# Written orders around the first norms, the gates and the last slots of a two-layer transformer kernel, y's stores on another queue, and no multiplications of the identity at the beginning

**Profile.** One profiled execution on the slowest core, in us unless ns is written; L12 is line 12 of the kernel. 1 busy time (PEld: TensorE's weight loads), 2 busy tenths in 40 slices (PEclk: granted clock), 3 DMA queues, 4 the chain that ended last, 5 costly groups with the idle time before them and its releaser, 6 DMA issues.

```text
span 2926.6 us, 52481 instructions; the slowest of 8 cores (2897.6 to 2926.6 us)
## 1 busy us (share of the span) xinstructions
PE 2845.1 (97%) x17548; PEld 1486.4 (51%) x17548; DVE 1597.2 (55%) x3889; ACT 872.7 (30%) x1489; POOL 436.8 (15%) x670
## 2 busy tenths in 40 slices
PE   6899999999999999998999899999999999999998
PEld 5445555555555555555664544455555555555554
DVE  5764545454555545376777665454545555554533
ACT  4122222222222222345663411222222222222232
POOL 2321111111111100210201041111111111111010
PEclk8999999999999999999999988999999999999999
DMA  7243333332323221530212043332323232322034
GB/s 214 70 140 102 87 93 96 87 94 80 94 79 88 84 76 40 148 102 18 71 30 80 12 117 93 96 92 87 99 83 93 83 89 77 94 81 86 32 92 144
DMA packets 147811, 257.74 MB, mean 88 GB/s; under 512 B 12896, under 2 KB 66656, under 8 KB 139360
## 3 DMA queue, kind: packets, MB, share of 16 engines
q1 hardware_dynamic: 134096, 174.14, 21.2%
q10 hardware_dynamic: 13456, 80.26, 8.4%
HBM read 245.44 MB, written 8.91 MB: 87 GB/s over the span
## 4 chain that ended last, share of the span: by engine, by line
PE 91%; DVE 4%; issue 2%; ACT 1%; DMA 1%; SPq 1%; DVEq 0%; POOL 0%; ACTq 0%; POOLq 0%
PE psp L634 74%; PE ctx L634 8%; PE psb L634 8%; DMA ARN<-fk_t 1%; DVE ARN L1426 1%; ACT QH L1112 1%; DVE U L1328 1%; PE psp L705 0%; PE ctx L647 0%; SPq L526 0%; DVE VACC L1267 0%; DVE VH L1341 0%; ACT L1068 0%; DVE VACC L1160 0%; DVE X L1292 0%
## 5 line engine op out<-in xcount | busy, mean ns | idle before, releaser
L1292 DVE SCALAR_TENSOR_TENSOR X<-psp,LNS,X 128x512 f32<-128x512 f32 x512 | 382.9, 749 | 674.4 <-PE psp L634 673.7
L1048 ACT ACTIVATE CTXH<-psb 128x512 bf16<-128x512 f32 x512 | 306.7, 599 | 864.2 <-PE psb L634 863.6
L1048 ACT ACTIVATE EXPT<-psb 128x512 bf16<-128x512 f32 x512 | 305.4, 597 | 838.7 <-PE psb L634 837.9
L634 PE MATMUL psp<-WA,XN 128*128 128x512 bf16 (+1 forms) x2048 | 423.7, 357 | 5.5 <-DVE VACC L1267 5.5
L634 PE MATMUL psp<-WB,ARN 128*128 128x512 bf16 x1792 | 419.6, 380 | 3.3 <-DVE X L1292 2.2
L1267 DVE SCALAR_TENSOR_TENSOR VACC<-psp,GTM,VACC 128x128 f32<-128x128 f32 x1536 | 420.1, 342 | 3.0 <-DVE VACC L1267 2.4
L634 PE MATMUL psp<-ARN 128*128 128x512 bf16 x1536 | 370.0, 385 | 1.4 <-DVE X L1292 1.4
L1264 DVE TENSOR_SCALAR VACC<-psp,GTM 128x128 f32<-128x128 f32 x512 | 173.8, 347 | 326.1 <-PE psp L634 314.8
L634 PE MATMUL psp<-WB,XN 128*128 128x512 bf16 x1280 | 311.3, 390 | 0.0
L634 PE MATMUL psp<-ARN,XN 128*128 128x512 bf16 x1280 | 300.3, 381 | 7.0 <-DVE VACC L1267 7.0
L634 PEld LDWEIGHTS psp<-WA,XN 128*128 128x128 bf16 x2048 | 200.7, 99 | 179.0 <-issue 28.0
(11 more groups left out here) (149 smaller groups left out, 2599.2 us busy)
## 6 DMA issues: line engine op xcount, KB each, us to landing
STG<-fo SPq DMA_DIRECT2D x256, 256.0 KB, 2.9
ARN<-gsc ACTq DMA_DIRECT2D x64, 1024.0 KB, 6.3
STG<-fv SPq DMA_DIRECT2D x246, 256.0 KB, 3.0
y<-X ACTq DMA_DIRECT2D x16, 512.0 KB, 7.0
STG<-fq_t SPq DMA_DIRECT2D x30, 256.0 KB, 2.9
STG<-fk_t SPq DMA_DIRECT2D x30, 256.0 KB, 3.3
X<-x SPq DMA_DIRECT2D x8, 512.0 KB, 16.9
X<-x ACTq DMA_DIRECT2D x8, 512.0 KB, 17.4
```

Of the source, the lines that this page charges most:

```text
L634: return pe.e.matmul(out, lhsT, rhs, start=start, stop=stop, skip_group_check=True)
L1048: S.es.on(act.e.activation(ES(r), BS[r % 2], AF.Exp, scale=SCALE_FFN))
L1292: S.o_ev.on(v.scalar_tensor_tensor(x, PSB[BANK["o", n, j]], RDEN(n)[:, j // 2:j // 2 + 1], x, ALU.mult, ALU.add))
```

**Old kernel.**

| what | value |
|---|---|
| time, median of 3 runs | 2904.46 us (2902.44 to 3063.37) |
| the profiled execution: time, span of its slowest core (7) | 2928.16 us, 2926.6 us |
| spans of all cores in it | 2897.6 to 2926.6 us; cores 0 to 5 up to 2901.8 |
| mean granted TensorE clock, cores 0 to 5; cores 6 and 7 | 0.990 to 0.992; 0.982 and 0.980 of full speed |
| busy on core 7: TensorE, VectorE, ScalarE, GpSimd | 97%, 55%, 30%, 15% |
| core 7, 0 to 20 us: TensorE busy; its clock | 12.68 us; 0.99 |
| core 7, 20 to 40 us | 11.51 us; 0.59 |
| core 7, 40 to 60 us | 14.66 us; 0.84 |
| core 7, 80 to 120 us, two stretches of 20 us | 15.96 and 15.62 us; 1.00 and 0.83 |
| core 7, 1680 to 1700 us (slot 0 of the second block) | 14.69 us; 0.83 |
| core 7, 1700 to 1850 us | its clock is 0.81 or 0.82 |
| core 0, 1700 to 1720 us | its clock is 1.00 |
| core 7, 2900 us to the end: TensorE busy; data moved | 19.30 us of 27; 311 GB/s |

**Task.**

```python
x = x + 0.5 * ffn(layernorm(x), ...)
x = x + attn(layernorm(x), ...)
x = x + 0.5 * ffn(layernorm(x), ...)

# ffn: 8 heads, 8 experts each, the best 2 of them used
gate_v = get_sel_gate(x, sel_v_w, rs)   # sigmoid, top 2 of 8, each divided by their sum
gate_o = get_sel_gate(x, sel_o_w, rs)
q = einsum('bsd,hpd->bhsp', x, q_w); k = einsum('bsd,hpd->bhsp', x, k_w)
xv = einsum('bsd,hedp->bshep', x, v_w)
v = einsum('bshep,bshe->bhsp', xv, gate_v)
att = softmax(einsum('bhqp,bhkp->bhqk', q, k) / sqrt(128))
ctx = einsum('bhqk,bhkp->bqhp', att, v)
out = einsum('bshep,hepd->bsd', ctx[:, :, :, None, :] * gate_o[..., None], o_w)
```

**Patch.**

- TensorE's 180 products of the identity with itself, which ran before anything else, are gone.
- In the first norm the order of TensorE's transposes, logits and first head's products is written down, and so is ScalarE's order of normalizing and evicting in both feed-forward blocks; the logits' eviction is parted from that of the queries and keys. VectorE's order in both norms is a new one, and in the second block TensorE's groups stand one tile later.
- ScalarE calls the exponential once on a small tile before slot 0.
- In slot 0 the value gates of the later 8 tiles are no longer made by VectorE in one go: VectorE keeps the two maxima and the weight, and GpSimd does the comparing, masking and multiplying (128x512 each), in a chain with the output gates' masking.
- In the last slots and at the handover to the middle block, the fourth quarter of the gated context is made some steps later than the other three. The statistics of the middle norm's first tiles stand some steps earlier.
- y's stores are issued by SyncE, each when its tile is done, and the last tile's in two halves.

The diff, cut to its core; what is left out gives the bank numbers a block index, since the two blocks now differ in their order:

```diff
+START_PE = ("t0 t1 t2 t3 t4 S0 t5 t6 t7 S1 t8 t9 t10 t11 k0 q0 k1 q1 t12 S2 t13 k2 "
+            "t14 q2 t15 S3 k3 q3").split()
+START_ACT = {
+    0: ("d0 n0 n1 n2 n3 d1 n4 n5 S0 n6 n7 d2 n8 n9 S1 n10 n11 K0 Q0 d3 K1 n12 n13 Q1 n14 S2 n15 g0 K2 Q2 "
+        "S3 g1 K3 Q3").split(),
+    1: ("d0 n0 n1 n2 n3 d1 n4 n5 n6 S0 n7 K0 d2 n8 Q0 n9 n10 n11 S1 d3 K1 n12 Q1 n13 n14 S2 n15 K2 g0 Q2 "
+        "S3 g1 K3 Q3").split(),
+}
+
 NORM_AHEAD = {
-    NSL - 2: ((7, "s0"), (9, "s1"), (11, "s2"), (13, "s3"), (15, "v0")),
-    NSL - 1: ((3, "h0"), (5, "s4"), (7, "s5"), (8, "t0"), (9, "p0"), (9, "s6"), (10, "t1"), (11, "p1"),
+    NSL - 2: ((5, "s0"), (6, "s1"), (8, "s2"), (10, "s3"), (11, "v0")),
+    NSL - 1: ((0, "h0"), (5, "s4"), (7, "s5"), (8, "t0"), (9, "p0"), (9, "s6"), (10, "t1"), (11, "p1"),
               (11, "s7"), (12, "t2"), (12, "v1"), (13, "p2"), (14, "t3"), (15, "p3")),
 }
 
...
-            if t2 in (0, 1, 4):
-                placed.append((t2, ("gate", ("om1", "v", "om2")[t2 // 2 + t2 % 2])))
+            if t2 in (0, 2, 4):
+                placed.append((t2, ("gate", ("first", "value", "output")[t2 // 2])))
...
+        if not ahead:
+            placed.append((4, ("ctl", n - 1)))
...
     yield ("ctx", NSL - 1)
     for j in range(6, 8):
         yield ("o", NSL - 2, j)
+    yield ("ctl", NSL - 1)
     for j in range(8):
         yield ("o", NSL - 1, j)
...
-    0: ("s0 s1 s2 s3 v0 s4 h0 s5 p0 s6 p1 s7 v1 p2 p3 h1 s8 p4 s9 s10 p5 s11 v2 p6 p7 h2 s12 p8 s13 p9 "
-        "s14 s15 v3 p10 p11 h3 p12 p13 p14 p15").split(),
-    2: ("a4 s0 a5 s1 a6 s2 a7 s3 v0 s4 h0 a8 s5 p0 a9 s6 p1 a10 s7 v1 p2 a11 h1 s8 p3 a12 s9 p4 a13 s10 p5 "
-        "a14 s11 v2 p6 a15 h2 s12 p7 s13 p8 s14 p9 s15 v3 p10 h3 p11 p12 p13 p14 p15").split(),
+    0: ("s0 s1 s2 s3 v0 s4 h0 s5 p0 s6 p1 s7 v1 p2 p3 h1 s8 s9 p4 p5 s10 p6 s11 v2 p7 h2 s12 s13 p8 s14 p9 "
+        "s15 v3 p10 h3 p11 p12 p13 p14 p15").split(),
+    2: ("s0 a4 s1 s2 a5 s3 v0 a6 h0 s4 a7 s5 a8 p0 s6 a9 p1 s7 v1 a10 p2 h1 a11 p3 s8 s9 a12 p4 s10 a13 p5 "
+        "s11 v2 a14 p6 h2 a15 p7 s12 s13 p8 s14 p9 s15 v3 p10 h3 p11 p12 p13 p14 p15").split(),
 }
 
...
-HAND_DVE = ("h1 o5 c o6 o7 s8 O0 g0 s9 O1 s10 O2 s11 v2 O3 k0 p4 O4 s12 k1 p5 O5 h2 s13 p6 O6 s14 p7 O7 "
+HAND_DVE = ("h1 o5 c o6 o7 d s8 O0 g0 s9 O1 s10 O2 s11 v2 O3 k0 p4 O4 s12 k1 p5 O5 h2 s13 p6 O6 s14 p7 O7 "
...
+        VM = [SC2[:, j * 64:(j + 1) * 64] for j in range(3)]
+        VGP = U1[:, 512:1024].rearrange("p (g e) -> p g e", e=8)
+        VGM = GSCR[:, 0:512].rearrange("p (g e) -> p g e", e=8)
+        VGE = GSCR[:, 512:1024].rearrange("p (g e) -> p g e", e=8)
+
         def spread8(m):
-            return m.rearrange("p (g o) -> p g o", o=1).to_broadcast([128, 128, 8])
+            return m.rearrange("p (g o) -> p g o", o=1).to_broadcast([128, m.shape[1], 8])
 
...
+            for i in range(NT - 1):
+                sp.wait_ge(S.o_ev, FHQ(1, H - 1, i // 4) * 8 + (i % 4) * 2 + 2)
+                S.y_out.on(sp.e.dma_start(y.ap()[:, i * D:(i + 1) * D], X[:, i * D:(i + 1) * D]))
+            for dh in range(2):
+                half = slice((NT - 1) * D + dh * 512, (NT - 1) * D + (dh + 1) * 512)
+                sp.wait_ge(S.o_ev, FHQ(1, H - 1, 3) * 8 + 7 + dh)
+                S.y_out.on(sp.e.dma_start(y.ap()[:, half], X[:, half]))
+            sp.wait_ge(S.y_out, NT + 1)
...
+            def mask_values(f):
+                gp.wait_ge(S.g_m1, f * 2 + 2)
+                gp.wait_ge(S.vgate, f * 2 + 1)
+                S.v_eq.on(gp.e.tensor_tensor(VGM, VGP, spread8(VM[0]), ALU.subtract))
+                gp.wait_ge(S.v_eq, f + 1)
+                n = S.v_mk.on(gp.e.tensor_scalar(VGM, VGM, 0.0, None, ALU.is_lt))
+                gp.wait_ge(S.v_mk, n)
+                S.v_mk.on(gp.e.tensor_tensor(VGM, VGM, VGP, ALU.mult))
+
+            def later_value_gates(f):
+                gp.wait_ge(S.g_m2, f * 2 + 2)
+                S.v_ge.on(gp.e.tensor_tensor(VGE, VGP, spread8(VM[1]), ALU.subtract))
+                gp.wait_ge(S.v_ge, f + 1)
+                n = S.v_gp.on(gp.e.tensor_scalar(VGE, VGE, 0.0, None, ALU.is_ge))
+                gp.wait_ge(S.v_gp, n)
+                n = S.v_gp.on(gp.e.tensor_tensor(VGE, VGE, VGP, ALU.mult))
+                gp.wait_ge(S.v_gp, n)
+                gp.wait_ge(S.v_w, f * 4 + 4)
+                S.vgate.on(gp.e.tensor_tensor(GTM[:, 512:1024].rearrange("p (g e) -> p g e", e=8), VGE,
+                                              spread8(VM[2]), ALU.mult))
+
...
-                        if n == 0 and t2 == 2:
+                        if n == 0 and t2 == 1:
+                            mask_values(f)
                             mask_largest(f)
+                            later_value_gates(f)
...
-            def warm_up():
-                pe.wait_ge(S.ident_in, 1)
-                for _ in range(180):
-                    mm(PSB[5][:, 0:128], IDT[:, :], IDT[:, :], True, True)
...
+            def start():
+                for step in START_PE:
+                    kind, k = step[0], int(step[1:] or 0)
+                    if kind == "t":
+                        norm_tile(0, k)
+                    elif kind == "S":
+                        select_gates(0, k)
+                    else:
+                        head_group(0, "qk".index(kind), 0, k)
+
             def ffn(f):
-                for i in range(NT):
-                    if f == 1 and i < 8:
-                        output_tile(i + 8)
-                    norm_tile(2 * f, i)
-                    if i >= 4 and i % 4 < 3:
-                        group(f, prologue_groups(i // 4 - 1)[i % 4])
-                for g in prologue_groups(3) + lead_groups():
+                if f == 0:
+                    start()
+                else:
+                    for i in range(NT):
+                        if i < 8:
+                            output_tile(i + 8)
+                        norm_tile(2, i)
+                        if i >= 4 and i % 4 > 0:
+                            group(1, prologue_groups(i // 4 - 1)[i % 4 - 1])
+                    for g in prologue_groups(3):
+                        group(1, g)
+                for g in lead_groups():
                     group(f, g)
...
-            warm_up()
...
+            def start(f):
+                for step in START_ACT[f]:
+                    kind, k = step[0], int(step[1:])
+                    if kind == "d":
+                        deviation(2 * f, k)
+                    elif kind == "n":
+                        normalize_tile(2 * f, k)
+                    elif kind == "S":
+                        evict_selection(f, k)
+                    elif kind == "g":
+                        sigmoid(f, k)
+                    else:
+                        evict_first_head(f, "QK".index(kind), k)
+
             def ffn(f):
-                for g in range(4):
-                    deviation(2 * f, g)
-                    normalize_tile(2 * f, 4 * g)
-                    normalize_tile(2 * f, 4 * g + 1)
-                    if g == 3 or (f, g) == (0, 2):
-                        evict_group(f, g - 2)
-                    normalize_tile(2 * f, 4 * g + 2)
-                    normalize_tile(2 * f, 4 * g + 3)
-                    if (f, g) == (1, 1):
-                        evict_group(f, 0)
-                sigmoid(f, 0)
-                evict_group(f, 2)
-                evict_group(f, 3)
-                sigmoid(f, 1)
+                start(f)
+                act.wait_ge(S.const_in, 5)
+                act.e.activation(LNS[:, 0:1], ONESF[:, 0:1], AF.Exp)
                 for n in range(NSL):
...
+                        if f == 0 and n == NSL - 2 and t2 == 13:
+                            deviation(1, 0)
                         if f == 0 and n == NSL - 1:
-                            if t2 in (2, 14):
-                                deviation(1, t2 // 14)
-                            if t2 in (5, 7, 9, 12):
-                                normalize_tile(1, (5, 7, 9, 12).index(t2))
+                            if t2 == 14:
+                                deviation(1, 1)
+                            if t2 in (3, 5, 7, 9):
...
-            for i in range(NT):
-                q4, tl = i // 4, i % 4
-                act.wait_ge(S.o_ev, FHQ(1, H - 1, q4) * 8 + tl * 2 + 2)
-                S.y_out.on(act.e.dma_start(y.ap()[:, i * D:(i + 1) * D], X[:, i * D:(i + 1) * D]))
-            act.wait_ge(S.y_out, NT)
...
+                S.g_m1.on(v.reduce_max(VM[0].rearrange("p (g o) -> p g o", o=1), VGP, AX.X))
                 S.o_m1.on(v.reduce_max(OM1.rearrange("p (g o) -> p g o", o=1), OGP, AX.X))
+
+            def value_weight(f):
+                m1, m2, w = VM
+                dve.wait_ge(S.v_mk, f * 2 + 2)
+                dve.wait_ge(S.g_m2, S.g_m2.on(v.reduce_max(m2.rearrange("p (g o) -> p g o", o=1), VGM, AX.X)))
+                dve.wait_ge(S.v_w, S.v_w.on(v.tensor_tensor(w, m1, m2, ALU.add)))
```

(86 more changed lines are left out.)

7 lines of the change are left out of this document (4 added, 3 removed).

**Outcome.** Change in run time: -0.75%.

| what | before | after |
|---|---|---|
| time, median of 22 runs each | 2904.47 us | 2881.51 us |
| ratio, 95% interval | | 0.9925, 0.9904 to 0.9947 |
| spans of the cores whose clock was undisturbed, profiled executions | 2897.6 to 2901.8 us | 2872.7 to 2879.2 us |

A forecast was written before the change was run, and what follows sets the result against it. TensorE was taken to set the pace nearly everywhere, so only its idle time at the edges could be gained: 9 + 4 + 5 + 2 + 4 - 2 = 22 us, 20 counted, giving 2884 us, range 2874 to 2898 us.

The forecast's parts named there:

- Value gates on GpSimd, 9 us: Slot 0 of both feed-forward blocks: moving most later value-gate work to GpSimd gives back some 9 us in all.
- 4 us for the clock behind the wait: Slot 0, products after the bank wait: low clock costs about 2 us more per block, 4 us in all.
- The wait of 5.3 us for a bank: Slot 0: TensorE's longest wait while VectorE makes the later value gates; five such waits sum to 12.4 us.
- most of it on GpSimd: Slot 0: most of VectorE's later value-gate work goes to GpSimd, the ground for some 9 us back.
- GpSimd's chain as a danger for the value gates: Slot 0: longer chain delays later gates and casts; with cold start 25 us more, about 2910 us; chance of slower 0.01.
- Written orders of the norms, 5 us: Norms: written orders save about a third of TensorE's 17.6 us of waits for normalized tiles, 5 us.
- The early exponential, 2 us: Before slot 0: calling the exponential early saves some 2 us of TensorE's 4.0 us of waits for exponentials.
- Stores, 4 us: Kernel end: y's stores that start earlier, and a last store of half the size, save 4 us.
- The identity's products, 2 us lost: Beginning: without these products TensorE's clock may be low in its first stretches, 2 us lost.

**Why the forecast total was right and two of its terms were not.**

The main cause of the 23 us (2904.5 to 2881.5 us, ratio 0.9925, 0.9904 to 0.9947) is the order of work at the edges of the stages, not the moved gates. Against 2880.5 us of the changed kernel (the median without the executions in which one die took over 1% longer), the kernel took 2888.9 us with the orders of the first and third norm put back alone, 8.4 us more; 2887.5 us with all four quarters of the gated context made at once again, 7.0 us more; and 2884.7 us with y's stores back on ScalarE's queue, 4.2 us more. In the traces of these three, the stages in which the part acts were longer by 6.6, 5.2 and 4.4 us. With the value gates back on VectorE it took 2883.9 us, 3.4 us more, and the stages in which they act were longer by 1.9 us at most. The four parts sum to 18.1 us by the stages and to 23.0 us by the times; 4.3 us of the difference are the attention block, which was longer in two of these runs though nothing in it was changed.

The forecast was 2884 us, in a range of 2874 to 2898 us, from a sum of 22 us of which 20 were counted, and 23 were measured. That the total fits is luck: one term was 11 us too high, and gains that were not in the sum made up for it. Term by term:

- **Value gates on GpSimd, 9 us, and 4 us for the clock behind the wait: this is the step that failed.** The wait of 5.3 us for a bank went in both blocks, as forecast. Two things took its place. First, GpSimd's longer chain pushed its casts and the output gates behind them. On core 0 VectorE had the output gates' weight ready at 104.8 us, but GpSimd came to those gates' last part only at 112.3 us, behind casts that had ended at 105.8 us before the change. So they were ready at 121.8 us, as before (121.7 us), but TensorE now came to them at 118.2 us and no longer at 129.4 us, and waited 3.9 us, with a low clock after that wait as after the old one. Second, VectorE kept more of the work than the forecast's "most of it on GpSimd" says: the maxima, their sum, the reciprocal and the weight stay with it. On core 0 its operations for the later value gates took 7.6 us before and 4.5 us after in the first block (1.8 us of that a product of 128x64 that GpSimd held up), and its additions into VH grew from 7.8 to 8.4 us. Its busy time in slot 0 fell by only 3.2 us in the first block and 2.7 us in the second, from 60.3 and 59.5 us. With the gates back on VectorE, slot 0 was 1.0 and 0.9 us longer, and the first of these is within what runs differ by: the term was worth 1 to 2 us and not 13. The forecast had named GpSimd's chain as a danger for the value gates; those came in time, and it was the output gates that TensorE waited for.
- **The new wait could be taken back, and most of the gain was lost again.** With the output gates' transposes two steps later slot 0 shrank by 6.3 and 7.2 us, and the slots behind it gave back 4.3 and 5.5 us, as TensorE now came to output weights that were still loading; 2.5 us more went in the attention block, and the time was 2881.5 us, not lower than without it. Slot 0 has VectorE, GpSimd's chain and the weights' stream close behind each other.
- **The fourth quarter, not in the sum at all: 5.2 us in the traces, 7.0 us in the run.** VectorE stood 2.8 us ahead of the old fourth quarter, three times in each block's last slots, with the addition that frees a bank behind it. It was read past, since TensorE's single waits for that addition were 0.7 us. In the last four slots of the second block they were three, and the stage shrank by 2.6 us; in the first block 2.6 us of the 3.8 us are the quarter's, and 1.2 us are left for the earlier statistics, which were not tried alone.
- **Written orders of the norms, 5 us: 4.1 us in the third norm, and up to 2.5 us in the first.** The size was a guess ("about a third" of the waits for normalized tiles), and the mechanism was right in the third norm: its waits for normalized tiles were 6.2 us on core 0 before and are 2.3 us. With the orders put back this stage was 4.1 us longer, outside the spread of the cores. In the first norm the traces of before and after show 3.5 us and the run with the orders put back 2.5 us, but five other runs that keep the new orders have their first score 0.6 to 1.2 us later than after has, and by the end of slot 0 no difference is left outside the runs' own. What the forecast did not name is that the first norm's orders also take away a wait of 5.4 us for the first head's weights, which GpSimd casts.
- **The early exponential, 2 us: consistent with the traces, not tried alone.** TensorE waited 1.9 us for the first exponential of each block, and no longer does; a wait of 0.8 us for a bank stands there now, so about 1 us per block is left. In the trace of after the table load takes 1.28 us (at 69.03 us on core 0) while TensorE has value products to do. The Trainium skill's "ScalarE: Activation LUTs" (What ACT_TABLE_LOAD costs) gives about 1283 ns for a load, and the trace agrees.
- **Stores, 4 us: 3.6 us in the traces of before and after, 4.4 us with the stores put back (4.2 us by the time).** The last addition to the end went from 6.0 to 2.4 us.
- **The identity's products, 2 us lost: nothing that can be seen.** With the 180 products put back the kernel took 2880.7 and 2884.6 us in two executions, and in the traces no stage was shorter with them by more than 0.1 us. They raised the clock (eight transposes in 0.61 us against 1.01 us), but TensorE waits for ScalarE there, and the clock fell again in the next wait of 4.2 us with and without them. The Trainium skill's "TensorE: Matmul & The Clock Gate" (What's actually happening) says that the slow clock is the default and that activity lifts it; the trace agrees, and adds that it only pays where TensorE is what the others wait for.
- **2.1 us in the handover and the attention block stay open.** Both kernels wait 4.3 to 4.7 us there for ScalarE's queries, and the clock is low behind it: on all eight cores of before the next 32 products took 8.9 to 9.5 us, and in after 6.9 to 7.5 us. But with the gates back on VectorE, where this stage's program is after's, they took 9.1 to 9.5 us on five cores and 7.0 to 7.5 us on three, and the stage took 286.2 to 289.2 us. So the change in the handover need not be what gained these 2.1 us; what decides how long the clock stays low was not isolated.

**What to carry to other kernels.**

When work moves from a busy engine to an idle one, follow the order in which the idle engine comes to its next product for the critical engine: the chain that was moved here was in time, and the product queued behind it held TensorE up for 4 us, so 13 us forecast became 1 to 2. Many short waits at a stage's edge (here three of 0.7 us) are worth as much as one long one, and they are found by comparing a stage's length, from mark to mark, and not by the list of longest waits. Compare it in several runs: a stage that nobody touched differed here by 2 us from run to run. A warm-up of TensorE is worth nothing that can be seen where TensorE waits for others before and after it, as here.

**What the runs showed of the hardware that was not expected.**

**VectorE and GpSimd hold each other up.** VectorE's addition of two 128x128 float32 halves into VH takes 0.29 us when GpSimd is idle. In slot 0 of after (timelines of GpSimd and VectorE, core 0):

```profile
112.27 1.96 POOL L636 TENSOR_TENSOR ARN<-U,SC 128x1024 f32<-128x1024 f32 x1
114.39 2.77 POOL L638 TENSOR_SCALAR ARN<-ARN 128x1024 f32<-128x1024 f32 x1 [0.16 <-POOL ARN L636]
```

```profile
109.75 0.29 DVE L1346 TENSOR_TENSOR VH<-VACC 128x128 bf16<-128x128 f32 x1
...
112.49 1.90 DVE L1346 TENSOR_TENSOR VH<-VACC 128x128 bf16<-128x128 f32 x1
...
116.82 0.29 DVE L1346 TENSOR_TENSOR VH<-VACC 128x128 bf16<-128x128 f32 x1
```

The addition that began 0.2 us after GpSimd's operation ended at 114.39 us, 0.16 us after that operation did. Another in the same slot took 1.71 us, and a product of 128x64 1.76 us. In slot 0 the fifteen such additions of the first block took 8.4 us together in after and 7.8 us in before, where 0.29 us each would be 4.4 us. The traces of before, after and the six runs have 282 of these additions that begin while a GpSimd operation on two tensors (TENSOR_TENSOR) is under way, and every one ends 0.14 to 0.20 us after it. In eight cases the two began together; there the addition took 0.29 us, and GpSimd's operation 2.1 us in place of 1.96 us.

GpSimd's operation on one tensor (TENSOR_SCALAR, the second row above) holds such an addition up only at its beginning: the one at 116.82 us began while it was running and took 0.29 us. In the same traces the additions that began in the first 0.83 us of such an operation of 2.77 us all ended 1.6 us before it did, and from 0.88 us on they took 0.29 or 0.30 us. The Trainium skill's "SBUF — State Buffer" (SBUF: two separate sides) says that VectorE's operations with two SBUF inputs and GpSimd's operations share a pair of ports as an exclusive lock, held for the whole instruction. The traces agree for GpSimd's operations on two tensors, and not for the one on one tensor. So work that is moved from VectorE to GpSimd is partly paid by VectorE.

**The clock after a wait is not the same from core to core.** In one program, the kernel with the gates back on VectorE, the handover and attention block took 286.2 us on one core and 289.2 us on another of the same run, and the difference of before and after in that stage is of this size.
